# Graph layer on 8 cores: two units by halves in place of three, and a last row group normalised on ScalarE

**Profiler page.** One profiled execution on the slowest core, in us unless ns is written; L12 is line 12 of the kernel. 1 busy time (PEld: TensorE's weight loads), 2 busy tenths in 40 slices (PEclk: granted clock), 3 DMA queues, 4 the chain that ended last, 5 costly groups with the idle time before them and its releaser, 6 DMA issues.

```text
span 162.0 us, 1985 instructions; the slowest of 8 cores (161.7 to 162.0 us)
## 1 busy us (share of the span) xinstructions
PE 156.0 (96%) x728; PEld 127.6 (79%) x728; DVE 133.7 (82%) x139; ACT 133.6 (82%) x126; POOL 0.8 (0%) x8
## 2 busy tenths in 40 slices
PE   7999999999999999999999999999999999999990
PEld 2668886888888888888888888888888888889980
DVE  1689899898999899999999987788877979983462
ACT  4566999999998999999999999889888099996100
POOL 1000000000000000000000000000000000000000
PEclk9999999999999999999999999999999999999999
DMA  7799999999999999999999888868878707200011
GB/s 105 236 313 346 343 341 334 255 304 329 271 309 296 317 290 335 312 322 307 318 319 313 279 243 316 275 229 202 251 239 259 243 20 233 91 0 0 4 34 36
DMA packets 8651, 38.75 MB, mean 239 GB/s; under 512 B 960, under 2 KB 1984, under 8 KB 5184
## 3 DMA queue, kind: packets, MB, share of 16 engines
q1 hardware_dynamic: 8352, 38.28, 74.9%
q10 hardware_dynamic: 288, 0.33, 0.7%
HBM read 38.08 MB, written 0.52 MB: 238 GB/s over the span
## 4 chain that ended last, share of the span: by engine, by line
PE 81%; DMA 5%; SPq 5%; DVE 3%; issue 2%; ACT 2%; DVEq 0%
PE mask_ps L564 16%; PE edge_ps L579 16%; PE edge_ps L575 16%; PE edge_ps L574 16%; PE mask_ps L565 16%; DMA raw<-adj 5%; SPq L279 3%; SPq L258 2%; PE node_out_ps L585 1%; ACT relu_out L338 1%; PE edge_out_ps L585 1%; DVE mask L409 1%; DVE x_lo L401 1%; ACT adj_hi L347 1%; DVE normed L466 0%
## 5 line engine op out<-in xcount | busy, mean ns | idle before, releaser
L416 DVE TENSOR_TENSOR adj_lo<-raw,adj_hi 128x2048 fp32r<-128x2048 f32 (+2 forms) x43 | 75.0, 1743 | 6.8 <-ACT adj_hi L347 6.6
L347 ACT ACTIVATE adj_hi<-raw 128x2048 fp32r<-128x2048 f32 (+2 forms) x43 | 63.4, 1478 | 8.6 <-DMA raw<-adj 5.6
L338 ACT ACTIVATE relu_out<-raw 128x2048 bf16<-128x2048 f32 x32 | 60.8, 1901 | 0.0
L574 PE MATMUL edge_ps<-adj_hi,x_hi 128*128 128x512 f32 (+1 forms) x140 | 51.3, 372 | 0.0
L575 PE MATMUL edge_ps<-adj_hi,x_lo 128*128 128x512 f32 (+1 forms) x140 | 51.2, 371 | 0.0
L564 PE MATMUL mask_ps<-mask,x_hi 128*128 128x512 f32 x128 | 50.5, 395 | 0.5 <-DVE mask L409 0.5
L565 PE MATMUL mask_ps<-mask,x_lo 128*128 128x512 f32 x128 | 49.9, 390 | 0.0
L409 DVE TENSOR_SCALAR mask<-raw 128x2048 fp32r<-128x2048 f32 (+2 forms) x43 | 40.9, 950 | 8.3 <-PE mask_ps L565 6.9
L579 PE MATMUL edge_ps<-adj_lo,x_hi 128*128 128x512 f32 (+1 forms) x140 | 36.6, 371 | 0.0
L574 PEld LDWEIGHTS edge_ps<-adj_hi,x_hi 128*128 128x128 f32 x140 | 26.4, 188 | 4.6
L575 PEld LDWEIGHTS edge_ps<-adj_hi,x_lo 128*128 128x128 f32 x140 | 26.4, 188 | 4.6
(11 more groups left out here) (37 smaller groups left out, 27.7 us busy)
## 6 DMA issues: line engine op xcount, KB each, us to landing
raw<-adj SPq DMA_DIRECT2D x27, 1024.0 KB, 7.1
x_stage<-x SPq DMA_DIRECT2D x7, 512.0 KB, 8.6
raw<-adj SPq DMA_DIRECT2D x11, 256.0 KB, 7.1
raw<-adj SPq DMA_DIRECT2D x4, 512.0 KB, 10.6
x_own<-x SPq DMA_DIRECT2D x3, 128.0 KB, 7.2
params_sb<-params SPq DMA_DIRECT2D x1, 320.0 KB, 8.6
raw<-adj ACTq DMA_DIRECT2D x1, 256.0 KB, 3.2
out<-normed SPq DMA_DIRECT2D x1, 256.0 KB, 2.3
```

The source lines that it names most:

```text
L338: act.activation(relu_out[:, g % 2], raw[:, g % RAW_RING], ACT.Relu, scale=NEG_SCALE, accum_out=neg_sums[:, g:g + 1]).then_inc(negatives_a ...
L347: act.activation(adj_hi[:, g % SPLIT_RING, span], raw[:, g % RAW_RING, span], ACT.Copy).then_inc(hi_ready, 1)
L416: dve.tensor_tensor(adj_lo[:, g % SPLIT_RING, span], raw[:, g % RAW_RING, span], adj_hi[:, g % SPLIT_RING, span].bitcast(F32), ALU.subtrac ...
L574: pe.matmul(into[:, rows], x_tile(x_hi, u, t), hi, start=first and t == t0, stop=False)
```

**Timings so far.**

| | before |
|---|---|
| median of 3 runs | 164.19 us (164.06 to 164.48) |
| the profiled execution's own time | 163.79 us |
| its span on the slowest core | 162.0 us (others 161.7 to 162.0) |
| granted TensorE clock, by core | 0.993 to 1.0 |
| TensorE busy | 156.0 us (96%) |
| VectorE busy | 133.7 us (82%) |
| ScalarE busy | 133.6 us (82%) |

**Computes.**

```python
pos = (adj > 0); neg = (adj < 0)                       # adj 8192 x 8192, x 8192 x 128
node = concatenate([pos @ x, neg @ x], axis=1) @ node_weight + node_bias
edge = (adj @ x) @ edge_weight + edge_bias
y = x + relu(node) + edge
out = (y - mean(y)) / sqrt(var(y) + 1e-5)              # over the 128 features of a row
```

**Patch.** Unit 29 is done whole, as the units before it are, and only units 30 and 31 are done by halves, so that one second half stands between the edge projection of the first half and the end of TensorE's units where two stood. The two row groups of the first half are no longer normalised right behind their reciprocal: one is written after the add of the last half, the other after the aggregation of its moments, and their store starts then. For the last row group VectorE computes a shift, minus the mean times the reciprocal, and ScalarE normalises the group with an Identity activation of that bias and scale and stores it; VectorE keeps the group before it. The waits of the second pass, which is not run here, are matched to that.

```diff
--- before.py
+++ after.py
@@ -78,7 +78,7 @@
     HALF = SUBS // 2
     FIRST_DONE = MIXED + UNITS
 
-    SPLIT_FROM = ALL - SPLIT_RING
+    SPLIT_FROM = ALL - 2
 
 
     order = work_order(BLOCKS, UNITS)
@@ -383,7 +386,10 @@
             sqrt_var(0, HALF, 2)
             sqrt_var(HALF, SUBS, 3)
             b, s0, s1 = rounds[-1]
-            act.wait_ge(normed_ready, len(rounds))
+            act.wait_ge(shift_ready, 1)
+            act.activation(normed[:, s0], rest_out_ps[s0], ACT.Identity, bias=shift[:],
+                           scale=rstd[:, s0:s1]).then_inc(last_rows_ready, 1)
+            act.wait_ge(last_rows_ready, 1)
             act.dma_start(out[b, :, s0 * F:s1 * F], normed[:, s0:s1].rearrange("p s f -> p (s f)")).then_inc(stored, 16)
 
 
@@ -513,9 +519,7 @@
             dve.wait_ge(edge_added, 2)
             mean_and_var(0, HALF)
             invert_std(0, HALF, 2)
-
             dve.wait_ge(stored, 16)
-            normalise(0, HALF)
 
             dve.wait_ge(half_done, 2)
             dve.wait_ge(edge_evicted, 2)
@@ -523,13 +527,18 @@
                 span = slice(s * P, (s + 1) * P)
                 dve.tensor_tensor(rest_support[:, span], rest_ps[:, span], edge_support[:, span], ALU.add).then_inc(
                     rest_evicted, 1)
+
+            rows_of(0, summed[:, 0])
             for s in range(HALF, SUBS):
                 dve.wait_ge(edge_projected, 3 + s - HALF)
                 dve.bn_stats(stats[:, s], rest_out_ps[s])
             aggregate(HALF, SUBS)
+            rows_of(1, summed[:, 1]).then_inc(normed_ready, 1)
             invert_std(HALF, SUBS, 3)
-            for s in range(HALF, SUBS):
-                rows_of(s, rest_out_ps[s]).then_inc(normed_ready, 1)
+
+            dve.scalar_tensor_tensor(shift[:], mean_var[:, SUBS - 1, 0:1], -1.0, rstd[:, SUBS - 1:SUBS], ALU.mult,
+                                     ALU.mult).then_inc(shift_ready, 1)
+            rows_of(HALF, rest_out_ps[HALF]).then_inc(normed_ready, 1)
 
 
             dve.wait_ge(flag_ready, 1)
@@ -634,20 +643,17 @@
                 return times_adj(rest_ps, g, 0, TILES, through(g), HALF, SUBS, first=first, last=last)
 
             pe.wait_ge(x_lo_ready, x_needed(ALL - 1, TILES))
-            mask_whole(ALL - 3)
             far = pe.mark_branch_hint_location()
-            first_half(ALL - 3)
             mask_whole(ALL - 2)
             mask_whole(ALL - 1)
             first_half(ALL - 2)
             project_node(LAST)
             first_half(ALL - 1, last=True).then_inc(half_done, 1)
-            second_half(ALL - 3, first=True)
+            second_half(ALL - 2, first=True)
             pe.wait_ge(constants_set, 2)
             pe.wait_ge(summed_up, 1)
             pe.matmul(total_ps, neg_total[:], ones[:], start=True, stop=True).then_inc(total_ready, 1)
             project_edge(2)
-            second_half(ALL - 2)
             second_half(ALL - 1, last=True).then_inc(half_done, 1)
 
             pe.wait_ge(identity_set, 1)
...
```

More of the change, by code:

```diff
@@ L142, in adj_resnorm @@
         rstd = sbuf("rstd", [P, SUBS], F32)
+        shift = sbuf("shift", [P, 1], F32)
         mask_ps = [psum(f"mask_ps_{b}", [P, COLS], F32) for b in range(BLOCKS)]
@@ L189, in adj_resnorm @@
         rstd_ready = semaphore("rstd_ready")
+        shift_ready = semaphore("shift_ready")
+        last_rows_ready = semaphore("last_rows_ready")
         normed_ready = semaphore("normed_ready")
@@ L314, in _ @@
                 for n, span in enumerate(again):
-                    store(*span, len(rounds) + n + 1)
+                    store(*span, len(rounds) + n)
                 sp.wait_ge(stored, 16 * (len(rounds) + len(again)))
@@ L430, in add_node @@
                 if nth > 1:
-                    dve.wait_ge(normed_ready, 1 if nth == BLOCKS else len(rounds) + nth - BLOCKS - 1)
+                    dve.wait_ge(normed_ready, 1 if nth == BLOCKS else len(rounds) + nth - BLOCKS - 2)
                 dve.tensor_tensor(summed[:], node_out_ps[b][:], b_node_sb.unsqueeze(1).broadcast_to([P, SUBS, F]),
@@ L665, in _ @@
             with nc.body("pe_negatives", valid_engines=[pe.engine]):
+                pe.wait_ge(last_rows_ready, 1)
                 for k in range(ALL):
@@ L674, in _ @@
                     if (b, u) == (LAST, 0):
-                        pe.wait_ge(normed_ready, len(rounds))
+                        pe.wait_ge(normed_ready, len(rounds) - 1)
                         project(edge_out_ps[LAST], rest_support, w_edge_sb[:], HALF, SUBS).then_inc(edge_projected, 1)
```

**After the run.** Slower: a run takes 0.61% more time than it did.

The changed kernel is slower: 165.35 us (164.92 to 166.04) against 164.41 us for the kernel before on the same chip, a ratio of 1.0061 with a 95% interval of 1.0046 to 1.0075. That lies above the predicted range.

A forecast was written before the change was run, and what follows sets the result against it. TensorE was taken to bound the kernel without a gap up to the end, then VectorE and ScalarE to the last store. The terms summed as +0.30 - 0.13 = +0.17 us, about 164.3 us, range 163.8 to 164.9 us.

The forecast's parts named there:

- +0.30, -0.13 and 0: Forecast shifts: add of the last half 0.30 us later, tail 0.13 us shorter, last store's landing unchanged at 2.0 us.
- TensorE's head start and the exposed wait: Near the end, TensorE ends 0.15 us sooner, but VectorE's statistics behind the edge projection delay the last half's add 0.30 us.
- The sum behind it: At TensorE's end: two half units take 2.88 us, whole 2.73; projection 1.28 us later, add at 156.92 instead of 156.62.
- "VectorE is free": VectorE before the last half's add: reciprocal ends at 155.61, VectorE free at 155.64, 1.91 us chain behind the projection.
- The tail: Reciprocal to last store: one-column operation 0.17 us, ScalarE activation 0.30 and semaphore, some 0.6 us; 0.1 to 0.15 gained.
- The table load: ScalarE's last wait: Identity might need its own table, a 1.28 us load, some 0.9 exposed: 165.2 us; slower overall 0.14.
- The two rows written in VectorE's waits: VectorE behind the last half's add: the first half's row writes nearly fit the waits of 0.38 and 0.36 us.
- The store itself lands in 2.0 us as before: End of the kernel: the last store was claimed to land in 2.0 us as before, no change.

**Why the prediction was wrong.**

The times below count from VectorE's mask of unit 31 and are medians over eight cores. The add of the last half is VectorE's sum (rest_support) behind TensorE's last half unit; the moments of the last two row groups rest on it. The kernel went from 164.41 to 165.35 us, a ratio of 1.0061 (1.0046 to 1.0075), where 164.3 us and no measurable change were forecast against 164.19. The traces account for that: the add of the last half came 0.63 us later (14.47 against 13.84), the tail gave back 0.08, and the end came 0.42 us later after ScalarE's last store issue: 0.97 us in all, of 0.94 measured. The forecast had +0.30, -0.13 and 0.

- **TensorE's head start and the exposed wait: right in mechanism and size.** The prediction said that with one half unit behind the edge projection VectorE's statistics would no longer hide, and that the add would start 0.30 us late on balance. With 19 instructions set into the changed kernel's VectorE stream ahead of an idle stretch, and nothing else changed, the add came at 14.12 us against 13.84 before: 0.28 us late. The sum behind it took twelve matmuls of 0.23 us as 2.73 us, which is 2.76; measured, TensorE ended its units 0.18 us sooner, where 0.15 was forecast, and the projection's add came 1.26 us later, where 1.28 was.
- **"VectorE is free" right behind the reciprocal: this step failed, by 0.35 us.** In the changed kernel 0.37 us of issue stand between the reciprocal and the add. The change took the two normalisations away that stood there, so the waits for the reciprocal and the first store moved onto the add, which then had four. One rides on the instruction; the others became two wait instructions ahead of it. The gap belongs to a place in VectorE's stream, not to the add: in the changed kernel it stands ahead of the 188th instruction that the trace lists, which is the add, and with 19 instructions set in ahead it stands again ahead of the 188th, now one of the added waits (0.41 and 0.42 us, counted from the end of the wait instruction ahead). An 8 KB transfer of an instruction queue follows 0.8 and 0.9 us behind it in both. This is read as VectorE passing into its next block of instructions; the trace doesn't name the blocks. With the stream lengthened, the add followed the reciprocal by 0.03 us, and the stretch to ScalarE's last issue fell from 17.43 to 17.08 us. In the kernel before the 188th instruction is the second of two normalisations in a row, and no gap is seen there.
- **The same cost shown by the waits' order.** With three units by halves put back and the rest of the change kept, the add was 0.54 us late with TensorE's half waited for in an instruction of its own; with the same four waits listed so that this one rides on the add, it came at 13.84 us as before. 0.17 us of it are the two wait instructions (measured by setting two met waits into the kernel before), 0.37 the passing into the next block. The Trainium skill, "Perfetto Trace Analysis", section "Identifying Dependency Chains", says that an instruction that waits on several engines can have EventSemaphore instructions put in front of it. The trace agrees: they take 0.02 and 0.05 us there.
- **The tail: right in sign, smaller.** From the reciprocal to ScalarE's store issue it took 0.71 us instead of 0.79, a gain of 0.08 and not 0.13, because the Identity activation took 0.46 us where 0.30 were taken from a copy of the same shape out of SBUF. The table load that was the forecast's strongest way to slower didn't come: the only load is the one at the start. The two rows written in VectorE's waits fitted, as forecast: from the add to the reciprocal's end it took 2.25 us in both.
- **"The store itself lands in 2.0 us as before": this step failed, by about 0.4 us.** The postponed rows also postponed the store of the first half, to 0.8 us ahead of SyncE's next store instead of 3.0. With only that store held back in the kernel before, to 1.0 us ahead, the end came 2.59 us after ScalarE's issue instead of 2.05, and the kernel took 164.97 us, 1.0055 (1.0038 to 1.0072). What it ran into is a 16 KB transfer of another instruction queue, under way in every kernel here when ScalarE's last store is issued: eight of the store's 128 packets started only when that transfer ended. Where it ended 0.06 and 0.18 us behind ScalarE's issue (two cores), the end came 2.07 and 2.08 us after the issue, so the closeness of the stores cost nothing there; where it ended 0.38 to 0.71 us behind (six cores), 2.36 to 2.81 us. In the changed kernel SyncE's last issue, 0.70 to 1.06 us long, ended 0.36 to 0.40 us behind that transfer on every core, and its store was the last to move. Two queues issuing at once showed no cost (issues of 0.33 and 0.37 us, 1.0015 (0.9997 to 1.0033)).
- **How sure the 0.4 us are.** No run moved the instruction transfer itself; its part is read from the traces. The size is known only roughly: kernels with the old tail ended 2.05 to 2.29 us after the issue, the changed one 2.47. The kernel with three units by halves and the waits reordered reached the issue 0.08 us sooner than before (16.80 against 16.88) and still took 1.0019 (1.0004 to 1.0034) as long, 0.3 us more, which makes it some 0.4 us. With the last two row groups stored by one transfer the end came at 2.27 us, yet the time, 1.0069 (1.0038 to 1.0099), showed no gain.

The main cause is thus in two parts: an add that VectorE reaches 0.63 us late, 0.28 us through the exposed statistics and 0.35 through a gap in VectorE's instructions that now stands on the path, and, for about 0.4 us, a store of the first half that is issued 2.9 us later and falls into an instruction transfer.

What stays open: whose instructions that transfer carries; why, with the store held back alone, SyncE's issue was held on four of the six late cores and on the other two only the packets; why the changed kernel ended at 2.23 and 2.34 us even on the two cores where the transfer ended 0.17 us behind the issue. The Trainium skill, "Perfetto Trace Analysis", section "DMA Instruction — HWDGE (DVE, Sync)", has the profiled time of a DMA issue begin with a wait for a generator that two sequencers share. By it two issues at once would lengthen each other; with both starting at 160.3 us they took 0.33 and 0.37 us, where apart they took 0.33 and 0.36, so the measurement decides against that for the 64 KB stores here.

**What to carry to other kernels.**

When instructions are taken out from in front of a wait, look at which wait then stands as an instruction of its own: the one that comes last should ride on the instruction that needs it, and the early ones can be waited for earlier. In a tail where tenths of a microsecond count, moving work into idle time also moves what that work releases, here a store, and a store that comes later may run into a transfer that it was clear of before. When cores of one run differ, compare them packet by packet. A "free" wait has to be followed to its last user.

**What the runs showed of the hardware.**

Ahead of the 188th instruction of VectorE that the trace lists, waits included, stood a gap of 0.41 to 0.42 us, where 0.04 to 0.05 us are usual between wait instructions, on all cores of the five kernels in which a wait instruction stood right in front of it and all it waited for had come. Where VectorE was still busy with the instruction ahead, or waited for TensorE anyway, it cost nothing. One packet of 8 KB (0.01 MB in the view) on the instruction queue follows each such place. The Trainium skill, "Advanced Engine Details and Errata", section "ISA Cache", gives the instruction cache two lines of 256 instructions, 16 KB each. The trace agrees as far as a fixed place in the stream goes, but the packet that moved with VectorE's stream is 8 KB, not 16.

A 16 KB packet of an instruction queue took 0.88 to 1.50 us near the end of the span, and one in 16 of a store's packets waited for it to end. With the first half's store held back and nothing else changed, a core on which that packet ended 0.06 or 0.18 us behind ScalarE's last issue lost nothing against the 2.05 us from that issue to the end before, one at 0.38 us lost 0.3 us, and four at 0.55 to 0.71 us lost 0.6 to 0.8 us.

An add that waits for TensorE alone started 0.08 us after the start of the reciprocal ahead of it, while that one was still running (0.17 us): waiting for the engine's own result, where it isn't needed, cost VectorE about 0.1 us.
